# An offset convolution without replicas, z rows in a ring shared by four images, and a two-stage fold on GpSimd

### What does this kernel compute?

```python
offs = conv3x3(h, offset_w, offset_b)            # 18 channels: dy, dx of nine taps
mask = 2 * sigmoid(conv3x3(h, mod_w, mod_b))     # 9 channels
sy = off_y + row + ky;  sx = off_x + col + kx    # sampling place of each pixel and tap
sampled = bilinear(h, sy, sx) * mask             # zero outside the image
out = einsum('nckhw,ock->nohw', sampled, weight) + bias
out = relu(batch_norm(out))
```

### What was edited?

Four things are done together.

- The offset convolution reads the padded rows in place, with K = 32, on 16 tiles of 32x32 (4 images x 4 chunks), in two steps of 144 matmuls. All four images of a step lie in four PSUM banks. GpSimd and VectorE split its output (not the turned one) in three bf16 parts, which go to `px` through the scratch tensor; the three-part split of h and of the weights, the copies and the turning back are gone.
- z rows are made in fp32 from the padded rows, for all four images at a time, into a ring of 10 rows for each image (with two more slots that repeat slots 0 and 1). Eight lead rows for all images are made between the convolution's taps. The sampling loop has rows outside and images inside.
- GpSimd folds in two stages, 27 slots to 14 and 14 to 8, each with one instruction for both tiles; VectorE sums 8 slots of both tiles with one instruction.
- The reach (how far the largest offset goes) is worked out inside the loop, in turns 8 to 22, instead of ahead of it.

```diff
-ZLEAD = 6
-ZSLOTS = HH + ZLEAD
+ZLEAD = 8
+ZRING = 10
+ZROWS = HH + 4
+STEPS = 2
 KEPT = 14
+SUMMED = 8
@@ SyncE: regrouping
-            rows_for(0, 1, 2, 3)
-            store_parts(0)
...
-            with sync.Fori(1, B) as b:
-                for q in range(NQ):
...
-                    load_piece(b, q)
+            for s in range(STEPS):
...
+                for q, done in enumerate((high_ready, mid_ready, parts_ready)):
+                    sync.wait_ge(done, B * (s + 1))
+                    for j in range(SPREAD):
+                        sync.dma_start(turned_parts[j].rearrange("(k q b) n -> k q b n", k=KK, q=NPART)[:, q],
+                                       parts[s][j * C + KK:j * C + 2 * KK, q, :, :]).then_inc(parts_stored, 16)
+                for j in range(SPREAD):
+                    g, at = j // 2, (2 * s + j % 2) * BANK
+                    sync.wait_ge(parts_stored, 16 * SPREAD * NPART * (s + 1))
+                    sync.dma_start(px[g * NXP:(g + 1) * NXP, :, at:at + BANK],
+                                   turned_parts[j].rearrange("(k r) n -> r k n", k=KK)).then_inc(px_ready[s], 16)
+            for n in CLOSES:
+                sync.wait_ge(zrow_saved, B * ((n - ZLEAD) // 2 + 1))
+                sync.dma_start(z_sb[:, :, ZRING:ZRING + 2, :].rearrange("p b a n -> p b (a n)"),
+                               z_sb[:, :, 0:2, :].rearrange("p b a n -> p b (a n)")).then_inc(ring_closed, 16)
@@ GpSimd: split ahead of the loop, folds in it
+            for s in range(STEPS):
+                for b in range(B + 1):
+                    if b < B:
+                        pool.wait_ge(cv_saved, B * s + b + 1)
+                        pool.tensor_copy(parts[s][:, 0, b, :], offc[:, s, b, :]).then_inc(high_ready, 1)
+                    if b > 0:
+                        pool.wait_ge(rest_ready, B * s + b)
+                        pool.tensor_copy(parts[s][:, 1, b - 1, :], rest[:, b - 1, :]).then_inc(mid_ready, 1)
...
                 pool.wait_ge(g_used, 2 * i + 2 + CREDIT)
-                for g in range(2):
-                    slots = prod[:, i % 2 * 2 + g, :].rearrange("p (a n) -> p a n", a=C // 2)
-                    moved = 3 * KK - KEPT
-                    pool.tensor_tensor(slots[:, :, 0:2 * moved], slots[:, :, 0:2 * moved], slots[:, :, 2 * KEPT:6 * KK],
-                                       ALU.add).then_inc(folded, 1)
+                slots = prod[:, i % 2 * 2:i % 2 * 2 + 2, :].rearrange("p g (a n) -> p (g a) n", a=C // 2)
+                moved = 3 * KK - KEPT
+                pool.tensor_tensor(slots[:, :, 0:2 * moved], slots[:, :, 0:2 * moved], slots[:, :, 2 * KEPT:6 * KK],
+                                   ALU.add).then_inc(half_folded, 1)
+                moved = KEPT - SUMMED
+                pool.wait_ge(half_folded, i + 1)
+                pool.tensor_tensor(slots[:, :, 0:2 * moved], slots[:, :, 0:2 * moved],
+                                   slots[:, :, 2 * SUMMED:2 * KEPT], ALU.add).then_inc(folded, 1)
+                if MAKERS < i <= MAKERS + B:
+                    pool.memset(z_sb[:, i - MAKERS - 1, 6:8, :], 0.0).then_inc(far_zeroed, 1)
@@ TensorE
+            def conv2_taps(s, taps):
+                for t in taps:
+                    dy, dx = t // 3, t % 3
+                    for j in range(SPREAD):
+                        r = step_chunk(s, j) * CH_ROWS + PAD_T - 1 + dy
+                        for b in range(B):
+                            at = (B * s + b) * BANK
+                            mm = pe.matmul(ps[j * C:(j + 1) * C, at:at + BANK], woff[b * C:(b + 1) * C, t, :],
+                                           xpad[b * C:(b + 1) * C, r:r + CH_ROWS, dx:dx + W],
+                                           start=t == 0, stop=t == KK - 1, tile_position=(b * C, j * C))
+            def z_rows(n, at, c0, c1):
+                for g in range(2):
                     for b in range(B):
+                        mm = pe.matmul(ps[g * W:(g + 1) * W, b * BANK + at:b * BANK + at + c1 - c0],
+                                       xpad[b * C:(b + 1) * C, n + g * HH, 1:1 + W], wz[b * C:(b + 1) * C, c0:c1],
+                                       start=True, stop=True, tile_position=(b * C, g * W))
...
+            pe.wait_ge(norm2, 2)
+            conv2_taps(0, range(KK)).then_inc(cv_ready, 1)
+            pe.wait_ge(norm2, 4)
+            conv2_taps(1, range(0, 3))
+            turn_step(0)
+            conv2_taps(1, range(3, 5))
+            for n in range(3):
+                conv2_taps(1, range(n + 5, n + 6))
+                lead(n)
+            conv2_taps(1, range(KK - 1, KK)).then_inc(cv_ready, 1)
+            for n in range(3, ZLEAD - 2):
+                lead(n)
+            turn_step(1)
+            for n in range(ZLEAD - 2, ZLEAD):
+                lead(n)
...
+            for i in range(NT // 2):
+                t, y, b = 2 * i, i // B * 2, i % B
+                if t == NT // 2:
+                    pe.wait_ge(px_ready[1], 16 * PX_DMAS)
+                pe.wait_ge(dist_ready, t + 3)
+                if 0 < i <= MAKERS:
+                    pe.wait_ge(zrow_saved, i)
...
+                if i < MAKERS:
+                    n, at = made_rows(i)
+                    z_rows(n, KK * HALF, at, at + ZH).then_inc(zrow_made, 1)
+                pe.wait_ge(hx_ready, t + 3)
+                if b == 0 and y + 4 in CLOSES:
+                    pe.wait_ge(ring_closed, 16 * ((y + 4) // ZRING))
@@ VectorE, ahead of the loop
+            split_step(0)
+            for n in DVE_LEADS[:2]:
+                lead_row(n)
+            vertical_weights(0)
+            for n in DVE_LEADS[2:]:
+                lead_row(n)
+            split_step(1)
+            vertical_weights(1)
+            for s in range(STEPS):
+                reaches(s)
@@ VectorE, in the loop
-            def add_up(i, g):
...
+            def add_up(i):
+                b, y = i % B, i // B
+                vector.wait_ge(folded, i + 1)
+                here = acc[:, ds(y, 2, step=HH // 2), b, :].rearrange("p g (a e) -> p g a e", e=2)
+                vector.tensor_reduce(here, prod[:, i % 2 * 2:i % 2 * 2 + 2, :]
+                                     .rearrange("p g (a n e) -> p g a e n", a=C // 2, e=2)[:, :, :, :, 0:SUMMED],
+                                     AX.X, ALU.add).then_inc(acc_ready, 2)
```

More of the change, by code:

```diff
@@ L228, in conv_deform_kernel @@
         parts_ready = sem("parts_ready")
-        tp_ready = sem("tp_ready")
-        tp_saved = sem("tp_saved")
-        px_ready = sem("px_ready")
+        px_ready = [sem(f"px_ready{s}") for s in range(STEPS)]
         mod_ready = sem("mod_ready")
@@ L329, in conv_deform_kernel @@
         ROOT_IN, ROOT_OUT, ROOT_TMP = 40, 44, 48
[L330 to L337, removed]
+        PX_DMAS = SPREAD
+        NLATE = 2 * B + 3
+        NORM2 = ((0, 17), (30, 49), (17, 30), (49, H))
         NORM1 = (17, 34, 49, H)
@@ L340, in conv_deform_kernel, with step_chunk, made_rows @@
         block = ctx.enter_context(nc.Block())
+        def step_chunk(s, j):
+            return 2 * s + j % 2 + 4 * (j // 2)
+        def made_rows(i):
+            return 2 * (i // B) + ZLEAD + i % B // 2, i % 2 * ZH
+        MAKERS = B * (ZROWS - ZLEAD) // 2
+        CLOSES = tuple(n for n in range(ZRING, ZROWS, ZRING))
         def att_piece(s, j, dy):
@@ L423, in _ @@
             sync.wait_ge(zeroed, 2)
[L424 to L426 removed]
+            for b in range(B):
+                sync.dma_start(woff[b * C:(b + 1) * C, :, 0:NOFF], d["woff"]).then_inc(late_loaded, 16)
             for b in range(B):
@@ L448, in load_piece @@
[L448 to L465, removed]
@@ L723, in _, with lead @@
+            def lead(n):
+                pe.wait_ge(off_saved, B)
+                for eng_leads, saved in ((DVE_LEADS, lead_low), (ACT_LEADS, lead_saved)):
+                    done = sum(m < n for m in eng_leads)
+                    if done:
+                        pe.wait_ge(saved, done)
+                z_rows(n, 0, 0, KW).then_inc(lead_made, 1)
             keep_clock(4)
@@ L753, in _ @@
-            pe.wait_ge(off_saved, NCH)
-            distance(0, 0, PAIR_BANKS[0])
-            pe.wait_ge(reach_read, 1)
-            distance(0, 1, PAIR_BANKS[1])
-            def z_row(n, u, bank=6):
-                for i in range(2):
-                    mm = pe.matmul(z_ps(u, bank), xs_sb[:, ds(n * P128, P128)], wzp[:, i, :],
-                                   start=i == 0, stop=i == 1)
-                return mm
-            pe.wait_ge(wzp_ready, 4)
-            keep_clock_short(3)
+            pe.wait_ge(norm2, 2)
@@ L769, in sample @@
+            for n in range(ZLEAD - 2, ZLEAD):
+                lead(n)
+            pe.wait_ge(px_ready[0], 16 * (1 + PX_DMAS))
+            pe.wait_ge(lead_low, len(DVE_LEADS))
+            pe.wait_ge(lead_saved, len(ACT_LEADS))
+            for u in range(2):
+                distance(0, u, PAIR_BANKS[u])
             def sample(out, w, z):
@@ new lines, in _, with tap @@
```

(144 more changed lines are left out.)

479 lines of the change are left out of this document (99 added, 380 removed).

### Where does the old version spend its time?

The page is one execution under the profiler, slowest core; times in us unless marked ns, Lnnn a source line. Parts: engine busy times, 40 slices in busy tenths (PEclk is TensorE's granted clock), DMA queues, the critical chain, the costliest instruction groups (busy, mean ns, idle before and its releaser), DMA issues.

```text
span 406.9 us, 15111 instructions
## 1 busy us (share of the span) xinstructions
PE 302.2 (74%) x6469; PEld 210.5 (52%) x6470; DVE 324.3 (80%) x628; ACT 246.7 (61%) x364; POOL 198.8 (49%) x221
## 2 busy tenths in 40 slices
PE   0579965286773389999989999889998898993460
PEld 0547412021331147777757777667776677772450
DVE  5671688609599827999989999899999899996266
ACT  1011553032462137888878888788888788883355
POOL 9000045895760004666646666566666467766000
PEclk9969999597796558999999999999999999998585
DMA  8840000776725442110001100001010000000005
GB/s 256 181 96 5 2 0 8 203 200 176 191 67 93 112 103 80 50 30 29 7 24 48 31 3 30 28 13 40 27 31 28 5 3 5 19 7 0 2 0 206
DMA packets 15148, 24.81 MB, mean 61 GB/s; under 512 B 5499, under 2 KB 6274, under 8 KB 15046
## 3 DMA queue, kind: packets, MB, share of 16 engines
q1 hardware_dynamic: 11573, 18.43, 16.9%
q0 software_dynamic: 1360, 3.31, 3.3%
q10 hardware_dynamic: 2150, 2.12, 2.1%
HBM read 8.62 MB, written 5.83 MB: 36 GB/s over the span
## 4 chain that ended last, share of the span: by engine, by line
PE 36%; ACT 28%; DVE 12%; SPq 7%; issue 7%; DMA 6%; POOL 1%; ACTq 1%; DVEq 1%; POOLq 0%
ACT hx L972 17%; PE ps L685 10%; PE ps L816 10%; ACT zreg L1055 8%; PE ps L618 5%; PE ps L698 3%; SPq L464 3%; SPq L362 3%; DVE prod L1358 2%; PE ps L825 2%; DMA hy<-xpad 2%; DMA x_sb<-in_x 1%; DVE x_sb L1453 1%; PE ps L629 1%; DVE prod L1223 1%
## 5 line engine op out<-in xcount | busy, mean ns | idle before, releaser
L588 POOL TENSOR_TENSOR prod<-prod 128x416 f32<-128x416 f32 x128 | 135.0, 1077 | 115.9 <-DVE prod L1358 115.9
L1358 DVE TENSOR_TENSOR prod<-ps,hy 128x480 f32<-128x480 f32 (+1 forms) x256 | 137.8, 601 | 13.7 <-PE ps L825 11.0
L825 PE MATMUL ps<-zreg,hx 64*64 64x96 f32 x4608 | 114.5, 249 | 0.0
L825 PEld LDWEIGHTS ps<-zreg,hx 64*64 64x64 f32 x4608 | 102.3, 134 | 7.6 <-issue 0.2
L972 ACT ACTIVATE hx<-ps 128x576 f32<-128x576 f32 x131 | 78.2, 649 | 44.1 <-PE ps L816 30.5
L1059 ACT ACTIVATE hx<-hx,rbias 128x1152 f32<-128x1152 f32 x64 | 81.1, 1267 | 0.0
L1366 DVE TENSOR_REDUCE areg<-prod 128x32 f32<-128x448 f32 x128 | 72.9, 610 | 0.5 <-POOL prod L588 0.4
L685 PE MATMUL ps<-preg,sel 26*128 26x288 bf16 x260 | 42.9, 284 | 27.6 <-ACT zreg L1055 17.8
L816 PE MATMUL ps<-wzp,sreg 128*128 128x144 bf16 x512 | 43.6, 229 | 0.0
L685 PEld LDWEIGHTS ps<-preg,sel 26*128 26x128 bf16 x260 | 20.0, 92 | 43.3 <-issue 31.1
L1055 ACT ACTIVATE zreg<-ps 128x576 f32<-128x576 f32 x64 | 42.1, 658 | 0.0
(11 more groups left out here) (172 smaller groups left out, 364.1 us busy)
## 6 DMA issues: line engine op xcount, KB each, us to landing
scratch<-zreg SPq DMA_DIRECT2D x12, 240.0 KB, 4.0
sreg<-scratch SPq DMA_DIRECT2D x12, 192.0 KB, 2.4
out<-x_sb SPq DMA_DIRECT2D x8, 256.0 KB, 2.1
x_sb<-in_x SPq DMA_DIRECT2D x3, 512.0 KB, 4.7
sreg<-scratch SPq DMA_DIRECT2D x4, 336.0 KB, 3.4
zreg<-xpad POOLq DMA_DIRECT2D x15, 66.0 KB, 3.9
zreg<-xpad SPq DMA_DIRECT2D x15, 66.0 KB, 4.0
areg<-xpad POOLq DMA_DIRECT2D x15, 66.0 KB, 2.6
```

The source lines that it names most:

```text
L588: pool.tensor_tensor(slots[:, :, 0:2 * moved], slots[:, :, 0:2 * moved], slots[:, :, 2 * KEPT:6 * KK], ALU.add).then_inc(folded, 1)
L825: return pe.matmul(g_ps(g, h)[u * W:(u + 1) * W, k - TAPS[h][0], :, :], hx[s, (t + u) % 4, k, :], z_sb[s, y + u + k // 3:y + u + k // 3 + ...
L1358: mul = vector.tensor_tensor(pv[:, n0:n1], gv, wv[:, n0:n1], ALU.mult)
```

### How long did it take before?

| | before |
|---|---|
| median of 3 runs | 407.77 us (407.27 to 411.45) |
| the profiled execution | 408.61 us, span 406.9 us |
| PE busy | 302.2 us (74%) |
| DVE busy | 324.3 us (80%) |
| ACT busy | 246.7 us (61%) |
| POOL busy | 198.8 us (49%) |
| 60 to 80 us | DVE 16.68, PE 8.04, POOL 13.96 us busy |
| 120 to 150 us | PE 2.79 + 4.33 + 5.65 us busy, granted clock 0.71, 0.50, 0.50 |
| 160 to 180 us (in the loop) | DVE 19.71, PE 18.19, ACT 17.75, POOL 13.16 us busy |

### Faster or slower?

New time over old: 0.942, so faster.

| | before | after |
|---|---|---|
| median (10 runs each) | 409.26 us (406.16 to 413.42) | 385.86 us (382.17 to 391.61) |
| ratio, 95% interval | | 0.942 (0.937 to 0.947) |
| the profiled execution, span | 406.9 us | 384.4 us |
| last matmul of the offset convolution ends | 119.5 us | 97.7 us |
| first products on VectorE | 153.8 us | 124.1 us |

The span fell by 22.5 us: 29.7 us ahead of the loop, less 5.1 us lost in the loop and 2.0 us behind it. The measured time lies in the forecast range (365 to 390 us), 10 us above its centre.

What follows compares the result with a forecast made beforehand. The prediction took the stretch ahead of the loop as what could shorten, and GpSimd as the loop's new limit at about 3.27 us a pair: 407.8 - 28 (front) - 5 (loop) + 1 (last fold) = 376 us, range 365 to 390.

Steps and rivals of the forecast that it cites:

- The way to end slower: In the loop: GpSimd's dependent second fold stretches the period to 3.8 us, adding 35 us, 411 us; slower given 0.03.
- The front: Ahead of the sampling loop: convolution in place on 16 tiles, first taps at 124 us, 28 us earlier.
- The 25 us estimated for the 576 instructions: Offset convolution ahead of the loop: 576 instructions at about 44 ns each, the first convolution's rate, some 25 us.
- The small steps in the loop: In the sampling loop: the reach chain moved inside was allowed a microsecond within the loop's 209 us.
- The period: Loop, per pair: VectorE falls to about 2.8 us, GpSimd becomes the limit at about 3.25 us, period about 3.27 us.
- The restarts for each image: In the loop before: restarts for each image cost 6.7 us beyond 64 pairs at 3.25 us, and they go.
- Behind the loop: After the loop: the longer last fold gives 1 us back; what follows 366.67 us stays.

### Why was the prediction right, and where it was off?

The forecast was 376 us (365 to 390), by 28 us gained ahead of the loop, 5 us in it and 1 us lost behind it. Measured were 385.9 us, 0.942 of the kernel before (409.3 us). The kernel is faster because the sampling loop starts 29.7 us earlier; all else together loses 7.1 us. The direction, this cause and the range held. The loop did not do what was forecast: from first to last products it takes 221.2 us instead of 216.1 us, 5.1 us more and not 5 us less, since one term was mis-sized by an order of magnitude. That the total still came within 10 us is in part luck: the mis-sized term cost some 15 us, smaller stops 4 us and the end 1 us, all beyond the forecast, while pairs faster than forecast gave back 8 us and the front 2 us. The way to end slower that the prediction named, a dependent second fold that stretches a pair to 3.8 us, did not come about.

- **The front, the main cause: forecast 28 us, measured 29.7 us.** The first products come at 124.1 us instead of 153.8 us. (The forecast was of the first taps, at 124 us; they came at 119.4 us, but VectorE was not free for the products until 124.1 us.) The 25 us estimated for the 576 instructions of the convolution came out (72.7 to 97.6 us), but as 34 ns each instead of 44 ns, with other work of TensorE between them. The offset convolution ends at 97.7 instead of 119.5 us, since it reads the padded rows in place, waits for no copies and keeps all 16 tiles of the array busy. The stretch from its end to the products shrinks from 34.3 to 26.4 us; in it the bf16 split of h, the turning back and most of the reach are gone, fewer transfers regroup, and most lead rows stand between the convolution's taps. The kernel before with only the 16-tile convolution took 393.7 us (ratio 0.964), and its first products came 13.1 us earlier; the other 16.5 us of the 29.7 came only with the rest of the change ahead of the loop. What each part of it does alone wasn't tried. In place without the 16 tiles is a loss: on four diagonal tiles the convolution took 67 us and the kernel 427.5 us.
- **The small steps in the loop: forecast 1 us, measured some 16 us.** This is the step that failed. The prediction priced the reach chain, once inside the loop, at a microsecond; ahead of the loop its 13 small steps had taken some 4 us in the kernel before. The trace of that kernel had a sign of the true price: beside a GpSimd operation one VectorE operation ahead of the loop took 1.67 us instead of 0.82 us. The 13 steps that turn the reach into codes made 13 pairs last 55.6 instead of 40.8 us, 14.7 us more; the turns with the reach itself added 1.2 us. Of the steps, those that read SBUF take 1.3 to 1.7 us instead of 0.2 to 0.3 us, as they wait for the end of the fold that GpSimd is in; the two memsets stay at 0.17 us. With GpSimd idle in the same turns the additions took 0.27 us; moved behind the loop all 13 steps took 0.17 to 0.28 us, 3.8 us in all, and the kernel took 375.3 us, 0.916 of the kernel before. So the change as made gives back over 10 us that it had won. Part of the 14.7 us is the clock: in six of these pairs TensorE ran in part at its lower level, and of the two pairs that hold only a memset the second still took 4.69 us.
- **The period: forecast 3.27 us with GpSimd as the limit, measured 3.14 us.** GpSimd's two stages take 1.97 and 1.03 us plus 0.1 us between, 3.11 us and not 3.25: one instruction over both tiles is shorter than two (1.97 against 2.11 us). The limit is the ring of TensorE and ScalarE, in which each waits for the other: distances and z rows, then ScalarE's copies, then the next distances. GpSimd needs only 0.03 us less. The fp32 z rows take 0.50 instead of 0.67 us in it, and that sets 3.14 us. The prediction had read the VectorE without gaps before as the limit; the ring had the same 3.25 us. The two-stage fold alone in the kernel before left the period at 3.25 us (ratio 1.009), and the changed kernel with one fold stage, where VectorE has more to sum, went back to 3.25 us (387.8 us, not to be told from 385.9 us). Neither part shortens a pair without the other.
- **The restarts for each image: gone, but not the loss.** The kernel before lost 8 us to them between its first and last products (the prediction's 6.7 us ended its count at the fold of the last pair but one). In their place stand smaller ones: 1.4 us where ScalarE waits for regrouped offsets until 131.2 us and TensorE runs in part at its lower clock, 1.6 us for four memsets of 0.58 us that GpSimd makes between folds in the last turns, where TensorE makes no z rows and GpSimd is the limit, and 1.4 us where TensorE stops for 1.75 us at 232 us with no wait that the profile shows. The last was not followed up; with the small steps moved behind the loop TensorE stops without a visible wait at 219.8 us, and two pairs there take 4.5 and 4.9 us.
- **Behind the loop: forecast 1 us lost, measured 2.0 us**, of which 0.9 us is the last pair's fold in two stages (3.0 instead of 2.1 us); the rest was not followed up.

That the steps wait for GpSimd agrees with what the Trainium skill says in "SBUF — State Buffer", section "SBUF: two separate sides": VectorE and GpSimd share one pair of SBUF ports as an exclusive lock for the whole instruction, taken by a VectorE operation in a two-port mode or with two SBUF inputs (the latter only against a GpSimd operation that reads SBUF, as the folds do). In this trace the scalar operation (1.60 us) and the two-input ones (1.67 us) wait, while the products (one PSUM input, 2.15 us with and without a fold beside them), the one-input sums (0.69 us) and the memsets (0.17 us) do not.

### What carries over to other kernels?

An operation's price belongs to its place: before moving small VectorE work into a loop, look at what GpSimd does there, and count each small operation of the kinds that waited here (two inputs in SBUF, 1.67 us; one scalar operation or copy from SBUF to SBUF, 1.60 and 1.62 us) as lasting until the running GpSimd instruction ends. When one engine has no gap, measure the other rings too; here a ring of two engines had the same period to 0.01 us, and shortening either alone gained nothing. Here the convolution with 32 channels in and out was worth reading in place only with independent work for rows and columns of the array, so that all 16 tiles ran; four tiles off one diagonal were not tried.

### What did the runs show of the hardware?

- A small VectorE operation waits out a long GpSimd instruction: 128 fp32 numbers in one partition, 0.28 us alone, 1.67 us in the loop when the fold beside it takes 1.96 us, and 1.27 us in the kernel with one fold stage, where the step begins later in that fold.
- fp32 matmuls of 32x32 tiles with 512 columns took 34 ns per instruction with 16 tiles in turn and 110 ns with four diagonal ones, at a granted clock of 1.00 in both.
- A GpSimd add of 832 fp32 elements a partition in one instruction took 1.97 us, two of 416 took 2.11 us.
- The waits at the small steps cost clock too: in eight of the 13 turns TensorE waited for the late products, 1.36 us at most and 9.5 us in all, and the granted clock was 0.85 (mean from 160.7 to 216.3 us) against 1.00 for the next 96 us; in pairs with the lower level (1.2 GHz) the taps took 2.8 to 3.2 us instead of 1.77 us. With the steps behind the loop those 13 pairs ran at 1.00.
